# A graph network's attention heads: who copies the second half's transposed weights out of PSUM

**Profile.** One profiled execution on the slowest core, in us unless ns is written; L12 is line 12 of the kernel. 1 busy time (PEld: TensorE's weight loads), 2 busy tenths in 40 slices (PEclk: granted clock), 3 DMA queues, 4 the chain that ended last, 5 costly groups with the idle time before them and its releaser, 6 DMA issues.

```text
span 239.5 us, 6816 instructions; the slowest of 8 cores (236.6 to 239.5 us)
## 1 busy us (share of the span) xinstructions
PE 218.2 (91%) x2510; PEld 155.7 (65%) x2511; DVE 167.9 (70%) x429; ACT 115.5 (48%) x309; POOL 33.4 (14%) x64
## 2 busy tenths in 40 slices
PE   7969999999986999999989999999899987999981
PEld 7755644677876666668588877777565534688530
DVE  1775758879754798868986576888876678746532
ACT  2431172245242953413635479999966446554100
POOL 5320315866507000000000000000000000000000
PEclk9988769999999999999999999999999999999999
DMA  6999200000000792000000000000039700000001
GB/s 133 294 334 338 107 4 3 5 0 3 3 1 0 131 172 52 0 3 1 4 3 3 3 0 3 3 3 0 3 126 276 302 1 3 0 3 0 0 4 53
DMA packets 2054, 14.24 MB, mean 59 GB/s; under 512 B 224, under 2 KB 224, under 8 KB 736
## 3 DMA queue, kind: packets, MB, share of 16 engines
q1 hardware_dynamic: 1872, 11.64, 15.1%
q0 software_dynamic: 144, 2.10, 4.9%
HBM read 15.57 MB, written 0.26 MB: 66 GB/s over the span
## 4 chain that ended last, share of the span: by engine, by line
PE 53%; DVE 7%; issue 5%; ACT 2%; DVEq 0%; ACTq 0%
PE ps L1103 9%; PE ps L1397 4%; PE ps L1744 3%; PE ps L1792 3%; PE ps L1444 3%; PE ps L283 3%; PE ps L1300 3%; PE ps L1457 3%; PE ps L1427 3%; PE ps L1781 3%; DVE picks L1933 2%; PE ps L1772 2%; PE ps L1078 2%; PE ps L1364 2%; PE ps L1348 2%
## 5 line engine op out<-in xcount | busy, mean ns | idle before, releaser
L184 PE MATMUL ps<-ones 128*128 128x128 f32 x146 | 23.2, 310 | 2.3 <-POOL ones L454 1.5
L184 PEld LDWEIGHTS ps<-ones 128*128 128x128 f32 x146 | 21.0, 222 | 3.8 <-issue 3.7
L1549 ACT ACTIVATE adjM<-ps,nmax 128x128 f32<-128x128 f32 x64 | 22.6, 377 | 0.0
L1103 PE MATMUL ps<-adjT,hn 128*64 128x256 f32 x192 | 21.8, 382 | 0.0
L1103 PEld LDWEIGHTS ps<-adjT,hn 128*64 128x64 f32 x192 | 13.3, 137 | 7.4 <-issue 1.0
L490 POOL TENSOR_TENSOR dd<-dd,beta 128x640 f32<-128x640 f32 x8 | 10.9, 1372 | 23.4 <-DVE beta L941 14.6
L1549 ACT ACTIVATION_READ_ACCUMULATOR adjM<-ps,nmax 128x1 f32 x64 | 14.0, 218 | 0.0
L1318 DVE SCALAR_TENSOR_TENSOR picks<-picks 128x512 f32<-128x512 f32 x16 | 10.3, 687 | 3.9 <-PE ps L1744 2.8
L1444 PE MATMUL ps<-ident,adjM 128*128 128x128 f32 x64 | 10.0, 280 | 3.0 <-DVE adjM L1636 3.0
L1310 ACT ACTIVATE picks<-ps,w_s 128x512 f32<-128x512 f32 x16 | 10.1, 685 | 5.4 <-PE ps L1300 4.3
L1636 DVE TENSOR_TENSOR adjM<-adjM,rz 128x512 f32<-128x512 f32 x16 | 11.1, 693 | 1.7
(11 more groups left out here) (331 smaller groups left out, 483.7 us busy)
## 6 DMA issues: line engine op xcount, KB each, us to landing
adjT<-adj_t SPq DMA_DIRECT2D x8, 1024.0 KB, 13.6
adj<-adj_n POOLq DMA_DIRECT2D x1, 2048.0 KB, 15.7
w_s<-w SPq DMA_DIRECT2D x1, 1701.0 KB, 21.8
w_s<-w SPq DMA_DIRECT2D x1, 704.5 KB, 7.6
w_s<-w SPq DMA_DIRECT2D x1, 257.0 KB, 3.8
xs<-x SPq DMA_DIRECT2D x1, 256.0 KB, 3.7
out<-adj SPq DMA_DIRECT2D x1, 256.0 KB, 3.1
```

Source lines behind the costliest of these rows:

```text
L184: nc.tensor.matmul(bank[b][:, 0:P], ones[:, :], ones[:, :], start=True, stop=True)
L1103: mm = nc.tensor.matmul(hid_in[a][half(par), :], hn[:, q, :], adjT[:, q, at:at + HALF // 2], start=False, stop=q == T - 1, skip_group_chec ...
L1549: nc.scalar.activation(Pb[:, s % 2, par, i, :], bank[2 * (s % 2) + par][:, i * COLS:(i + 1) * COLS], ACT.Exp, bias=top_g[:, s, par, i:i + ...
```

**Timings so far.**

| | us |
|---|---|
| runs, median (lowest, highest) | 240.5 (240.29, 242.3) |
| the profiled execution, its own time | 241.16 |
| span of its slowest core in the trace | 239.5 |
| spans of its eight cores | 236.6 to 239.5 |
| busy in the span: PE, DVE, ACT | 218.2, 167.9, 115.5 |
| L1558 ACT, copies of transposed weights, x16 | 9.6, 600 ns each, idle before them 2.3 |
| L1628 DVE, maxima, x16 | 10.9, 687 ns each, idle before them 1.8 |
| L1636 DVE, products with the inverse sums, x16 | 11.1, 693 ns each, idle before them 1.7 |
| L1444 PE, transposes of the weights, x64 | 10.0, idle before them 3.0 |

**Reference program.**

```python
def gat_layer(x, graph, W, b):
    h = x @ W
    s = jnp.einsum('bnd,bmd->bnm', h, h) * graph
    s = jnp.where(s == 0.0, NEG_INF, s)
    a = jax.nn.softmax(s, axis=2)
    return jnp.einsum('bnm,bmd->bnd', a, h) + b
...
heads = jax.vmap(lambda W, b: gat_layer(flow_x, graph, W, b))(Wh, bh)   # 8 heads, 64 -> 128
x = jax.nn.leaky_relu(cat, negative_slope=0.01)
out = gat_layer(x, graph, W_out, b_out)
```

**Modification.** ScalarE copies only the first half's transposed weights, in one place at the end of its step. VectorE copies the second half's, of the step before, behind the first half's norm and maximum and ahead of the second half's norm. One semaphore becomes two.

```diff
                 def weights_turned(s, par):          # TensorE
                     eng.wait_ge(q_["normal"], 2 * s + par + 1)
                     if s >= 1:
-                        eng.wait_ge(q_["turned_out"], 2 * (s - 1) + par + 1)
+                        eng.wait_ge(q_[("turned_s", "turned_v")[par]], s)
...
                 def values(s):                       # TensorE
-                    eng.wait_ge(q_["turned_out"], 2 * (s + 1))
+                    eng.wait_ge(q_["turned_s"], s + 1)
+                    eng.wait_ge(q_["turned_v"], s + 1)
...
-                def weights_turned(s, par):          # ScalarE
-                    eng.wait_ge(q_["turned"], 2 * s + par + 1)
+                def weights_turned(s):
+                    eng.wait_ge(q_["turned"], 2 * s + 1)
                     if s >= 2:
                         eng.wait_ge(q_["values"], s - 1)
-                    nc.scalar.activation(PT[:, s % 2, par, :, :].rearrange("p b c -> p (b c)"), bank[4 + par],
-                                         ACT.Copy).then_inc(q_["turned_out"], 1)
-
-                for s in range(STEPS + 1):
-                    if s < STEPS:
-                        weights(s, 0)
-                    if 1 <= s <= STEPS:
-                        weights_turned(s - 1, 1)
-                    if s < STEPS:
-                        weights(s, 1)
-                        weights_turned(s, 0)
+                    nc.scalar.activation(PT[:, s % 2, 0, :, :].rearrange("p b c -> p (b c)"), bank[4],
+                                         ACT.Copy).then_inc(q_["turned_s"], 1)
+
+                for s in range(STEPS):
+                    weights(s, 0)
+                    weights(s, 1)
+                    weights_turned(s)
                     if s == STEPS - 1:
                         for i in range(EARLY // 2):
                             biased(eng, i)
...
+                def weights_turned(s):               # VectorE
+                    eng.wait_ge(q_["turned"], 2 * s + 2)
+                    if s >= 2:
+                        eng.wait_ge(q_["values"], s - 1)
+                    nc.vector.tensor_copy(PT[:, s % 2, 1, :, :].rearrange("p b c -> p (b c)"), bank[5])\
+                        .then_inc(q_["turned_v"], 1)
...
                 for s in range(STEPS + 2):
                     for par in range(2):
                         if s < STEPS:
                             normalised(s, par)
                         if s + 1 < STEPS:
                             top(s + 1, par)
+                        if par == 0 and 1 <= s <= STEPS:
+                            weights_turned(s - 1)
                     if s == STEPS + 1:
                         for i in range(EARLY // 2):
                             leaky_item(eng, i)
                     if s >= 2:
                         sums_out(s - 2)
```

More of the change, by code:

```diff
@@ L1267, in gnn_stack @@
         q_ = sems("heads", "split1 rest split2 split3 y y_s y_v gathered xc_s xc_v far_p far_s far_v vt vt_s vt_v "
-                           "scores top weights inverse normal turned turned_out values ot_v own")
+                           "scores top weights inverse normal turned turned_s turned_v values ot_v own")
         def taken(host, *sizes):
```

**Effect.** Slower: a run takes 1.6% more time than it did.

The changed kernel takes 244.02 us (median, 243.32 to 244.51) against 240.39 us beside it: ratio 1.0157, 95% interval 1.0115 to 1.0198. It is slower by 3.6 us. The profiled execution took 244.42 us, the span of its slowest core is 242.9 us.

A forecast was written before the change was run, and what follows sets the result against it. The prediction took a TensorE-VectorE ring of 4.11 us per head-loop step as the bound. Six added copies of 0.68 us (4.1), less some 0.4 at the first and last steps, gave +3.7 us: 244.2 us, between 242.4 and 245.8.

The forecast's parts named there:

- The ring: Head loop: scores, first-half maximum, second-half reciprocal, product and transposes, next scores; sets the 4.11 us step, and the copy enters it.
- The sum: Whole kernel: six steps times 0.68 us is 4.1, less some 0.4 at first and last steps, giving +3.7 us.
- ScalarE isn't the limit: Head loop: ScalarE has slack, since its first-half copy itself waits 0.22 us for TensorE.
- nothing leaves the ring in return: Head loop: VectorE's copy of about 0.68 us enters the ring, while ScalarE's removed 0.60 us copy shortens nothing there.
- The busy sum as a floor: VectorE, each step: instruction durations total about 3.8 us of 4.11, about 4.5 with a second copy; no way round.
- The second path: TensorE, each step: values products wait for VectorE's copy, moving second-half transposes from 163.96 to about 164.7.
- The strongest other way: Head loop: VectorE packs the copy into idle places, leaving TensorE's 3.87 us a step; about 239.0 us; faster by over 1%: 0.03.

**Why the prediction was right, and where its steps missed.**

The main cause, as measured: the change put a 0.68 us VectorE copy between the maximum of the first half and what TensorE waits for before it can issue the next scores. That lengthened the step of the head loop from 4.11 to 4.76 us, and the kernel from 240.4 to 244.0 us. With nothing changed but the copy's place, ahead of the maximum instead of behind it, the kernel took 241.17 us and the step 4.16 (the kernel before, run beside it: 240.61 us).

- **The ring.** The prediction named a ring of scores, maximum, second-half reciprocal and product, second-half transposes, next scores, at 4.11 us, and said that the copy goes into it whole. Right for the change: the maximum still starts 1.6 us after the scores, and all that follows is later. For the kernel before it was not the whole ring, as the third point says.
- **The sum.** It took 0.68 us in six steps, less 0.4, and came to +3.7 and 244.2 us; measured 244.02. The six intervals from one call of scores to the next that have a copy in them grew by 0.47, 0.88 and 0.64 or 0.65 in each of the other four, 3.94 in all against 4.1. The 0.4 was to come back at the first and last steps; the first gave nothing (4.99 in both kernels), the last 0.64, and 0.11 went behind it.
- **"ScalarE isn't the limit", "nothing leaves the ring in return".** This step missed: ScalarE, which the prediction took to have slack, was in the ring. With ScalarE freed and the later copies left out, the step was 3.99 us, 0.12 below the step before. ScalarE's 0.22 us wait for TensorE in front of its first-half copy was read as slack of the whole engine; but the exponentials of the second half ended within 0.1 us of the maximum, both stood in front of the reciprocal, and it was ScalarE that held it, by 0.10. The copy's true price in its place is 0.77 us: some 0.60 is the distance at which VectorE's next instruction follows it, the rest lies mainly in the path through the values. The relief of ScalarE hid 0.12 of it. That 0.68 a step came near the 0.65 measured rests on these two offsetting, which was luck.
- **The busy sum as a floor.** The prediction added up the durations of VectorE's instructions in a step, with a second copy, to about 4.5 us and took this as a sign that VectorE's order leaves no way round. It missed: with the copy ahead of the maximum VectorE never idles and the step is 4.16 us. Consecutive instructions of 0.68 us start 0.60 to 0.61 apart, so their durations overlap by 0.08. By the 4.5, no place on VectorE would have been good; by the 4.16, one was nearly free.
- **The second path.** It was foreseen that the values products wait for the copy and push the transposes from 3.56 to about 4.3 us after the scores; it was 4.17 (162.71 to 166.88). It is this path that binds, by an estimated 0.13 us: with the copy put behind the second product, so that only the values path runs through it, the step grew to 5.64 us and the kernel to 251.76.
- **The strongest other way,** 239.0 us with the copy in VectorE's idle places and only TensorE's own 3.87 us a step left, did not come: those places lie ahead of the maximum, where VectorE waits 0.5 us for the scores, and the change put the copy behind it. Even with the copy ahead of it the kernel was 0.39% slower than before and not faster.

The Trainium skill, in Perfetto Trace Analysis, section "Identifying the Most-Contended Engine", advises to find the engine with the highest occupancy and to optimize it first; for TensorE it goes by useful arithmetic against the peak and by the share of weight loads, not by that of matmuls. ScalarE was that engine here, with 11.66 us busy of 12.33, ahead of VectorE's 10.90 and TensorE's 9.36 of weight loads; relieving it earned 0.12 us a step, and what it lost cost 0.77 on an engine that was less busy. In this stretch the measurement decides: the waits, and not the shares, show what to change. On the price, the Trainium skill's VectorE: DVE Perf Modes, section "Why PSUM operands drop a tier", puts any fp32 operand from PSUM at the lowest rate. The trace agrees as far as it goes: VectorE's copy of 128x512 from PSUM took 0.68 us, as much as its two-input product of the same size, 0.69. No run here made the same copy from SBUF.

What stays open: the interval from scores 3 to 4 grew by 0.88 and not by 0.65. In it VectorE idles 0.46 us between the reciprocal and the product, which so starts 0.63 us behind the reciprocal and not 0.27, and no other engine is named; the same 0.46 stands in that step with the copy ahead of the maximum. Its cause was not tried. The 0.13 us between the two paths is an estimate from one step, and no run separates them at the place that the change chose.

**What to carry to other kernels.**

Before work is moved to an engine that has room in the mean, find where in its order the room lies: here half a microsecond of idle time lay in front of an instruction that waits for TensorE, and the copy was put right behind that instruction. Read an engine's floor from the distance between starts of back-to-back instructions, not from the sum of durations. When two inputs of an instruction arrive within 0.1 us of each other, both engines are in the ring, and relieving one earns only that tenth.

**What the runs showed of the hardware.**

VectorE's instructions overlap in the record: a 0.68 us copy, maximum or product is followed by the next start after 0.60 to 0.61 us. The product, which waits for the reciprocal's result, starts only behind the reciprocal's end, by 0.10 us (165.52 and 0.17 long, then 165.79).

TensorE's clock can fall inside a busy loop. With the copy behind the second product, TensorE stood idle for 1.86 us in each 5.64 us step. On core 6 the granted clock fell in the middle of the loop to 0.50, the 1.2 GHz level, at about 160.2 us, 1.4 us after such an idle had ended and while TensorE worked, and one scores call took 2.08 us instead of 1.16. It fell in the loop on three more cores; on core 0, with the same idle of 1.86 us in each step, it stayed at 1.00, 2.4 GHz. The slowest core's span was 250.4 us, core 0's 245.2. At 0.98 us of idle a step, as after the change, the granted clock of three steps was 1.00. The Trainium skill's TensorE: Matmul & The Clock Gate, Part 1, has just these two levels, set by how busy TensorE has been recently. The trace agrees with the levels, and with the direction in that the clock fell only in the loop with the longer idle; the two cores show that equal waits needn't end alike.
